# Silus of u's first two blocks set apart, and y of the first pair taken one unit later, in a Mamba tower

**Profiler page.** How to read it: one execution, slowest core, us unless ns; L and a number is a source line. 1 busy time by engine, 2 the same in 40 slices (tenths; PEclk the granted TensorE clock), 3 DMA queues, 4 the chain that set the end, 5 groups by cost and what they waited for, 6 DMA issues and landing times.

```text
span 1245.2 us, 13347 instructions
## 1 busy us (share of the span) xinstructions
PE 1002.9 (81%) x4502; PEld 678.8 (55%) x4502; DVE 1005.5 (81%) x1145; ACT 639.2 (51%) x1033; POOL 886.3 (71%) x418
## 2 busy tenths in 40 slices
PE   6566996897699779859967996797675688989998
PEld 6334554655464565537545654654463665666554
DVE  1767898999999999999899999989999966454231
ACT  2357575467556655755675565557543421323332
POOL 2358989888998988899898989989998823111000
PEclk9966988898799689879977997998686689999999
DMA  8013444444544444444444454454575300000011
GB/s 236 0 61 128 138 143 165 138 145 144 172 135 142 156 157 153 131 162 142 154 155 145 137 182 140 138 167 137 173 256 178 127 1 1 1 1 1 1 34 34
DMA packets 85631, 149.73 MB, mean 120 GB/s; under 512 B 11873, under 2 KB 17719, under 8 KB 85145
## 3 DMA queue, kind: packets, MB, share of 16 engines
q1 hardware_dynamic: 85180, 148.37, 36.2%
q10 hardware_dynamic: 384, 0.52, 0.1%
HBM read 146.24 MB, written 2.62 MB: 120 GB/s over the span
## 4 chain that ended last, share of the span: by engine, by line
PE 52%; DVE 17%; issue 8%; POOL 7%; ACT 5%; DMA 3%; SPq 0%; POOLq 0%; DVEq 0%; ACTq 0%
PE psum L636 15%; PE psum L703 11%; DVE psum L1381 9%; PE psum L967 4%; PE psum L679 4%; DVE state L1388 4%; PE psum L644 3%; POOL state L538 3%; DMA b_bc<-bc_scratch 3%; PE psum L893 3%; POOL state L527 2%; PE psum L869 2%; PE psum L942 2%; DVE state L1381 2%; PE psum L856 2%
## 5 line engine op out<-in xcount | busy, mean ns | idle before, releaser
L527 POOL TENSOR_TENSOR state<-dtu,b_bc 128x1024 f32<-128x1024 f32 x256 | 597.6, 2357 | 71.3 <-PE psum L703 71.2
L703 PE MATMUL psum<-ident,state 128*128 128x128 f32 x2048 | 316.8, 313 | 183.7 <-DVE state L1388 172.3
L703 PEld LDWEIGHTS psum<-ident,state 128*128 128x128 f32 x2048 | 277.9, 163 | 278.1 <-DVE state L1388 155.6
L1078 ACT ACTIVATE psum<-dt,a_neg 128x512 f32<-128x512 f32 x512 | 332.5, 682 | 186.3 <-DVE state L1388 152.3
L1381 DVE TENSOR_TENSOR_SCAN psum<-psum,state 128x512 f32<-128x512 f32 x176 | 205.3, 1212 | 20.1 <-ACT psum L1078 16.5
L1381 DVE TENSOR_TENSOR_SCAN psum<-psum,carry,state 128x512 f32<-128x512 f32 x176 | 215.8, 1272 | 5.7 <-ACT psum L1078 4.7
L1388 DVE TENSOR_TENSOR state<-psum,c_bc 128x1024 f32<-128x1024 f32 x176 | 215.3, 1223 | 5.5
L636 PE MATMUL psum<-normT,fold_w 128*128 128x512 f32 x448 | 201.5, 592 | 0.2 <-ACT normT L1004 0.2
L538 POOL TENSOR_TENSOR state<-state,c_bc 128x1024 f32<-128x1024 f32 x80 | 188.4, 2356 | 13.7 <-issue 13.7
L636 PEld LDWEIGHTS psum<-normT,fold_w 128*128 128x128 f32 x448 | 80.6, 190 | 81.5 <-issue 81.5
L1381 DVE TENSOR_TENSOR_SCAN state<-psum,carry,state 128x512 f32<-128x512 f32 x80 | 98.0, 1267 | 6.0 <-ACT psum L1078 6.0
(11 more groups left out here) (128 smaller groups left out, 1121.8 us busy)
## 6 DMA issues: line engine op xcount, KB each, us to landing
b_bc<-bc_scratch SPq DMA_DIRECT2D x256, 256.0 KB, 3.6
c_bc<-bc_scratch SPq DMA_DIRECT2D x256, 256.0 KB, 3.7
w<-in_w SPq DMA_DIRECT2D x2, 1024.0 KB, 8.0
out<-resid SPq DMA_DIRECT2D x8, 256.0 KB, 2.1
conv_bc<-in_f_conv_w SPq DMA_DIRECT2D x1, 1024.0 KB, 8.6
conv_bc<-in_b_conv_w SPq DMA_DIRECT2D x1, 1024.0 KB, 12.0
proj_w<-in_proj_w SPq DMA_DIRECT2D x1, 635.2 KB
ids<-in_ids SPq DMA_DIRECT2D x1, 512.0 KB
```

What stands on the lines that cost most here:

```text
L527: pool.tensor_tensor(state[:, n % RING, :, :], dtu_s[slot_of(c)][:, 2 * pair:2 * pair + 2, :], b_bc[:, r, :].unsqueeze(1).to_broadcast([P, ...
L703: mm = pe.matmul(y_block(t, m2), state[:, n % RING, m2, t * P:(t + 1) * P], ident[:, :], is_transpose=True, start=(opens and t % 2 == 0 an ...
L1078: act.activation(banks[:, m2, :], dt_s[slot_of(c)][:, m, :], ACT.Exp, scale=a_neg[:, d, q, m:m + 1]).then_inc(decay_ready, 1)
```

**Timings so far.**

| what | value |
|---|---|
| median of 3 runs | 1244.44 us (1244.17 to 1252.53) |
| profiled execution, and its span | 1246.95 us, 1245.2 us |
| busy over the span: TensorE, VectorE, GpSimd, ScalarE | 81%, 81%, 71%, 51% |
| TensorE busy between 470 and 510 us | 40.00 of 40.00 us, granted clock 1.00 |
| VectorE busy in the same stretch | 36.88 us |
| VectorE's waits before `take_y` for TensorE's reduction | 10.9 us in 7 |
| VectorE's waits for ScalarE before the scans of unit 13 (17 us or so ahead of `take_y`), chunks 0 to 6 | 1.72, 1.56, 2.74, 1.56, 2.79, 1.55, 2.74 us |

**Task.**

```python
u = silu(conv(u_part) + conv_b)              # 512 channels
x_dbl = u @ xproj_w.T                        # dt rank 16, B 16, C 16
dt = softplus(x_dbl[..., :16] @ dt_w + dt_b)
h = exp(dt * A) * h + dt * B * u             # scan over time, 16 states a channel
y = (einsum(h, C) + u * D) * silu(z)
out = y @ out_w.T
```

**Modification.** ScalarE applied the silus of u's blocks 0 and 1 both behind the decays of unit 12, under one table change. Now block 0's stands behind unit 10 and block 1's behind unit 13, each with the exp table loaded again after it. On VectorE, y of a chunk's first pair was taken after the scans of unit 17 and is now taken after the scans of unit 18; y of the second pair is taken after unit 1 of the next chunk, as before. TensorE's order is the same.

```diff
-TAKE_AT = 1
...
                 if c + 1 < NCH:
                     x_ = c + 1
-                    if i == 12:
+                    if i == 10:
                         silu_u(x_, 0, SIDE_A)
+                        exp_tables()
+                    if i == 13:
                         silu_u(x_, 1, SIDE_B)
                         exp_tables()
                     if i == 17:
...
                     scan(c, i, 0)
                     scan(c, i, 1)
-                    if i == TAKE_AT and c > 0:
+                    if i == 1 and c > 0:
                         take_y(c - 1, 1)
-                    if i == NST + TAKE_AT:
+                    if i == NST + 2:
                         take_y(c, 0)
                     if not on_pool(unit(c, i)):
                         weigh(c, i)
```

**Effect.** The kernel now needs 1.2% more time.

The changed kernel took 1264.51 us in the median of four runs (1264.06 to 1268.77); the kernel before took 1248.49 us in its four runs of the same comparison. The ratio is 1.0124, with a 95% interval of 1.0075 to 1.0173: slower by 1.2%, above the predicted range. The kernel before spreads of its own accord: 31 later runs lie between 1243.15 and 1257.79 us, median 1253.12, those under 1249 us with a mean granted TensorE clock of 0.879 to 0.888 and the longer ones with 0.874 to 0.880. The traced run of before, 1246.95 us, is one of its short ones: the spans of the two traces lie 17.1 us apart (1262.3 and 1245.2), but the median of the changed kernel's four runs only 11.4 us above that of the 31.

A forecast was written before the change was run, and what follows sets the result against it. The prediction took TensorE, busy 40.00 of 40.00 us, to pace the stretch of u's projections. No gain from the silus and 0.66 us lost per chunk, 4.6 us over seven chunks, gave 1249 us, within 1239 to 1254.

The forecast's parts named there:

- no gain from the silus: Before unit 13's scans: VectorE's 1.56 us wait goes, but it waits for unit 18's decays instead, as TensorE paces u's projections.
- The two table loads added a chunk: On ScalarE, from splitting the silus of blocks 0 and 1: the extra loads cost nothing visible.
- the order of y, scans and weighing: VectorE at unit 18: y comes behind the scans, so weighing ends at 509.05 instead of 508.39, 0.66 us lost per chunk.
- the step from there to the end: Behind unit 18's weighing: nothing added to the 0.66 us per chunk; GpSimd's drives, about 2 us later, stay within slack.
- TensorE's later reduction of unit 17: After x's projection starts: it delays GpSimd's drives by about 2 us, within their slack.

**Why the prediction was wrong.**

The prediction was 1249 us within 1239 to 1254: no gain from the silus, because TensorE paces the stretch of u's projections, and 0.66 us a chunk lost by y's later place, 4.6 us in all. The kernel took 1264.5 us.

**The main cause is the later y, not the silus.** With y of the first pair moved one unit later and the silus left as they were, the kernel took 1265.17 us, 1.0102 times the kernel before; with the silus moved and y left, 1252.64 us, 0.9991 times. In the traces most of the loss, 15.7 of 20.3 us, is time that TensorE's work took longer at half clock where the next chunk starts.

**Right: the silus win nothing.** With the silus moved alone VectorE's waits before unit 13 went, 14.7 us in seven chunks; it waited 6.8 us one or two units later instead, and its waits for y's last reduction rose from 10.9 to 18.5 us. TensorE was busy in all of the 40 us from 470 to 510 in the trace before, so what VectorE gained there it waited for later. The two table loads added a chunk showed no cost, as forecast. The page "ScalarE: Activation LUTs" of the Trainium skill, under "What ACT_TABLE_LOAD costs", gives 1283 ns for the load and 1380 ns of drain for each switch; the trace agrees with the first (1.28 us) and shows nothing of the second, since the load started 0.02 us behind the silu (505.10 + 0.69, then 505.81 us) and the next exp 0.02 us behind the load (505.81 + 1.28, then 507.11 us).

**Right in mechanism and size, but not the whole: the order of y, scans and weighing.** The forecast was that taking y no longer fills VectorE's wait for unit 18's decays, 0.66 us a chunk. Counted from x's projection, the weighing of unit 18 ended 0.68 us later in the chunk that the forecast was worked out for, and 0.67 or 0.87 in the others: 5.5 us in seven chunks, against 4.6 forecast.

**Wrong: the step from there to the end, which took TensorE's rate as given.** The prediction's sum stopped at the weighing of unit 18. It said that TensorE's later reduction of unit 17 would be taken up by slack, and put everything behind it at nothing. For the work itself that held: with this reduction delayed 1.8 us by extra matmuls and y in its old place, the six units scanned next kept their places to 0.01 us in all seven chunks, and the kernel took 1244.3 us, 0.9949 times before. But TensorE's rate didn't stay. At the start of the fifth chunk the trace after has the granted clock at 0.50 (1.2 of 2.4 GHz) through the 7 us ahead of the first out-projection and the first 4 us of it, where before it was back at 1.00 when the out-projection began. There the 16 matmuls of two reductions took 3.68 us for 1.97 and the out-projection 5.68 for 3.72. The out-projection heads a stretch in which TensorE is busy all the time, and a slow one made that stretch longer by the same 1.8 to 2.0 us. Over the seven traced chunks 20.3 us were lost: 10.2 in the reductions and transposes ahead of the out-projections, in five chunks, and 5.5 in the out-projections themselves, in three, both at half clock; the other 4.6 lie ahead of them, where the 5.5 us of the order are netted with stretches at half clock that moved both ways.

**How far the clock is shown.** With six matmuls a chunk that compute nothing of use, put among the transposes at its start, the changed kernel fell by 12.2 us to 1252.35, with the out-projections at 3.72 us in all seven chunks and the 16 matmuls ahead of them at 1.97 us in six; the trace gives 12.4 us for it. The same matmuls took the kernel before from a median of 1253.12 us to 1243.35. By these medians they win 2.4 us more in the changed kernel, by the lowest runs 11.7 (1264.06 to 1249.91, against 1243.15 to 1240.70); so the traces show the clock's share in a short run of before, and for its median run the share is open. With TensorE kept busy in both the later y still costs 9.0 us, 8.0 of them in the traced chunks. So far is the late y behind, summed over seven chunks, at the scans of unit 22 already: 5.5 us by the order and 2.5 in the five chunks whose first z projection ran at half clock for a part (2.79 to 3.30 us, against 1.88 with y in its old place). The plainest evidence is one program, with the late y and some extra matmuls behind x's projection, which took 1242.39 us in the run with a mean clock of 0.899 and 1264.67 to 1269.57 us in three with 0.875 to 0.878. The page "TensorE: Matmul & The Clock Gate" of the Trainium skill, in its Part 1 on the clock gate, says that "the default state is throttled, and activity releases the throttle", and that the window in which activity is watched runs freely and isn't reset by the start of a kernel, so that one kernel measures differently from run to run. The spread of 1242.39 to 1269.57 us fits that; no run here shows that this is its cause.

**The base was off as well.** The prediction added to 1244.44 us, the median of three runs; 31 later runs of the same kernel have a median of 1253.12 us, 8.7 more. Its traced run was one of the short ones, with the first out-projections at full clock in seven chunks, and the prediction took that for how the kernel always runs. Of the 15.5 us between forecast and result, by the 31 runs, 8.7 are this base and 6.8 the loss beyond the 4.6 us that were forecast.

**Left open:** what in the shift makes the clock fall later. It isn't the new wait of 2.1 us for y alone: with that wait filled to 0.3 us, three of four runs still took 1264.67 us or more, and the traced one of them had the half clock at the out-projections of four chunks. Nor is it a later reduction as such. And what made the fourth of these runs 22 us shorter is open as well.

**What to carry to other kernels.**

A wait that VectorE has in any case, here for decays that hang on TensorE's projection, is best left filled with work that has to be done anyway: taking y in it was free, and behind the next scans it cost 0.67 to 0.87 us a chunk. Where TensorE alternates between waiting and pacing, read the granted clock at the point where it begins to pace, in several runs if they spread: here a shift of under 1 us in the order put a half-clock stretch onto that point, and this cost more than the shift. Cheap matmuls into a bank that was about to be overwritten, placed in the wait ahead of that point, held the clock up here; such an experiment, made in both kernels, helps to tell how much of a loss is clock. And take the base of a forecast from enough runs to see their spread.

**Of the hardware, not expected.**

- Six matmuls of 128x512 per chunk that compute nothing of use, 5.3 us of TensorE's time each chunk, made both kernels faster, by 12.2 us (1264.51 to 1252.35) and 9.8 us (1253.12 to 1243.35), with the mean granted clock up from 0.874 to 0.898 and from 0.880 to 0.903 in the traced runs. For the changed kernel the trace shows where they win it; for the kernel before it shows no gain in the chunks (456.21 against 456.27 us), and the gain stands in the median alone.
- The places of the half clock repeated with the order of the program: the traces of the changed kernel and of the one with y alone moved have the same three out-projections at 5.5 to 5.7 us and the same four at 3.7, and the chunks of the kernel before and of the one with the silus alone moved agree to 0.01 us.
- Of four runs of one program one was 22 us shorter than the other three, with nothing but the granted clock to tell it apart in the run data (0.899 against 0.875 to 0.878).
